# Two wide cross-attentions: the low-half probability pass with full 128-column weights in place of half-array pairs

### What does this kernel compute?

```python
def _L2_xattn_ref(x, context, Wq, Wk, Wv, Wo, bo):
    q = (x @ Wq).reshape(b, n, h, d).transpose(0, 2, 1, 3)
    k = (context @ Wk).reshape(b, -1, h, d).transpose(0, 2, 1, 3)
    v = (context @ Wv).reshape(b, -1, h, d).transpose(0, 2, 1, 3)
    attn = jax.nn.softmax(jnp.einsum('bhid,bhjd->bhij', q, k) * d ** (-0.5), axis=-1)
    out = jnp.einsum('bhij,bhjd->bhid', attn, v)
    return out.transpose(0, 2, 1, 3).reshape(b, n, h * d) @ Wo + bo
```

### Which lines change?

`attend_low` issues, for each of the 8 key tiles, one full matmul into z1 and one full matmul into z2 with all of columns 128 to 255, as `attend_high` does for z2. The eight half-array matmuls of a pass (four pairs) become eight full ones. The number of instructions on TensorE stays the same: 16 matmuls with 16 weight loads in each of the 64 passes. The product of the low probabilities with the low context of the last 64 channels is now added too. Waits, semaphores and all other engines are as before.

```diff
-                    for n in range(4):
-                        for m in (n, n + 4):
-                            hi = 0 if m < 4 else 256
-                            PE.matmul(bank(4 + g % 2, 256), CN[:, b * KT + m, hi:hi + 128], l_[:, m, :, :],
-                                      start=False, stop=m == 7)
-                        for e, m in ((0, n), (1, n + 4)):
-                            ins = PE.matmul(bank(4 + g % 2, 256, rows=half(e), at=256),
-                                            CN[:, b * KT + m, 128 + 64 * e:192 + 64 * e], l_[:, m, :, :],
-                                            start=False, stop=n == 3, skip_group_check=True)
+                    z1, z2 = bank(4 + g % 2, 256), bank(4 + g % 2, 256, at=256)
+                    for n in range(KT):
+                        kt = b * KT + n
+                        hi = 0 if n < 4 else 256
+                        PE.matmul(z1, CN[:, kt, hi:hi + 128], l_[:, n, :, :], start=False, stop=n == KT - 1)
+                        ins = PE.matmul(z2, CN[:, kt, 128:256], l_[:, n, :, :], start=False, stop=n == KT - 1,
+                                        skip_group_check=True)
                     ins.then_inc(xa_Z, 1)
```

### What did one profiled run look like?

The page is one execution under the profiler, slowest core; times in us unless marked ns, Lnnn a source line. Parts: engine busy times, 40 slices in busy tenths (PEclk is TensorE's granted clock), DMA queues, the critical chain, the costliest instruction groups (busy, mean ns, idle before and its releaser), DMA issues.

```text
span 1697.1 us, 22614 instructions
## 1 busy us (share of the span) xinstructions
PE 1439.9 (85%) x9148; PEld 886.4 (52%) x9148; DVE 877.0 (52%) x1631; ACT 644.0 (38%) x890; POOL 115.8 (7%) x76
## 2 busy tenths in 40 slices
PE   5967578899999998786889999999846788886975
PEld 3556367355555556564845555555532555554543
DVE  5545421466566552434246566565266766664434
ACT  4502011355555551110135555555112556453202
POOL 0000000000000000000000000000030434230000
PEclk9975589899999999785789999999965999897985
DMA  5210126255565665001225565556400232230000
GB/s 198 79 50 1 49 99 248 35 107 102 107 106 100 105 109 171 1 0 75 100 44 100 106 106 100 106 106 110 121 25 25 77 103 95 87 126 11 1 0 13
DMA packets 283976, 140.22 MB, mean 83 GB/s; under 512 B 271840, under 2 KB 271840, under 8 KB 277472
## 3 DMA queue, kind: packets, MB, share of 16 engines
q1 hardware_dynamic: 283872, 138.77, 34.0%
HBM read 71.10 MB, written 0.52 MB: 42 GB/s over the span
## 4 chain that ended last, share of the span: by engine, by line
PE 74%; DVE 14%; issue 6%; ACT 3%; POOL 2%; DMA 1%; POOLq 0%; SPq 0%; ACTq 0%; DVEq 0%; PEldq 0%; PEld 0%
PE ps L226 28%; PE ps L1595 5%; PE ps L1559 4%; PE ps L1581 4%; PE ps L1598 3%; PE ps L1582 3%; PE ps L1583 3%; PE ps L1561 3%; PE ps L1560 3%; PE ps L1562 3%; PE ps L1566 2%; PE ps L1522 2%; PE ps L1542 2%; PE ps L1613 2%; PE ps L1619 2%
## 5 line engine op out<-in xcount | busy, mean ns | idle before, releaser
L885 DVE TENSOR_REDUCE wk<-ps 128x1 f32<-128x1024 f32 x128 | 156.8, 1225 | 233.0 <-PE ps L1566 233.0
L545 ACT ACTIVATE wk<-ps,wk 128x1024 f32<-128x1024 f32 x128 | 142.7, 1115 | 237.9 <-DVE wk L885 237.9
L226 PE MATMUL ps<-ring,wk 128*128 128x256 f16 (+2 forms) x1032 | 169.4, 318 | 36.8 <-DVE wk L1411 32.1
L226 PE MATMUL ps<-wk,ring 128*128 128x512 f16 (+4 forms) x896 | 188.2, 364 | 9.7 <-ACT wk L710 2.4
L226 PEld LDWEIGHTS ps<-ring,wk 128*128 128x128 f16 (+2 forms) x1032 | 126.8, 129 | 81.5 <-DVE wk L1411 38.7
L554 ACT ACTIVATE wk<-wk 128x1024 f16<-128x1024 f32 x128 | 146.9, 1148 | 53.6 <-DVE wk L892 53.6
L900 DVE SCALAR_TENSOR_TENSOR wk<-wk 128x1024 f16<-128x1024 f32 x128 | 163.4, 1277 | 2.4 <-ACT wk L554 2.4
L226 PEld LDWEIGHTS ps<-wk,ring 128*128 128x128 f32 (+1 forms) x896 | 110.4, 167 | 64.7 <-issue 26.3
L226 PE MATMUL ps<-wk 16*64 16x64 f32 (+7 forms) x1012 | 89.5, 287 | 25.4 <-DVE wk L1372 11.1
L463 POOL TENSOR_TENSOR rstd<-rstd,cst 128x4 f32<-128x4 f32 x13 | 13.1, 1010 | 1372.4 <-DVE rstd L841 1372.4
L1559 PE MATMUL ps<-ctx_T,ring 128*128 128x512 f16 x256 | 97.7, 382 | 3.6 <-DVE ring L881 3.0
(11 more groups left out here) (293 smaller groups left out, 2322.4 us busy)
## 6 DMA issues: line engine op xcount, KB each, us to landing
ring<-units SPq DMA_DIRECT2D x50, 1024.0 KB, 5.7
ring<-context SPq DMA_DIRECT2D x16, 384.0 KB, 3.9
wk<-context SPq DMA_DIRECT2D x16, 384.0 KB, 3.2
ring<-wk SPq DMA_TRANSPOSE x120, 3.1
ring<-units SPq DMA_DIRECT2D x2, 768.0 KB, 6.5
xn<-wk SPq DMA_TRANSPOSE x64, 3.1
xnT<-wk SPq DMA_TRANSPOSE x64, 3.1
cst<-consts SPq DMA_DIRECT2D x1, 912.5 KB, 5.2
```

Source lines behind the costliest of these rows:

```text
L226: return PE.matmul(out, lhsT, rhs, start=start, stop=stop)
L545: ACTE.activation(WXP[:, t % 2, :], bank(2 * (t % 2), 1024), ACT.Exp, bias=WNM[:, t % 4:t % 4 + 1], accum_out=WRS[:, t % 4:t % 4 + 1]).the ...
L885: DVE.tensor_reduce(WNM[:, t % 4:t % 4 + 1], bank(2 * (t % 2), 1024), X, ALU.max, negate=True).then_inc(xa_max, 1)
```

### What were the times without the change?

| what | value |
|---|---|
| median of 3 runs | 1697.69 us (1694.96 to 1699.32) |
| the profiled execution's own time | 1698.85 us |
| its span | 1697.1 us |
| mean granted TensorE clock over the span | 0.881 |
| PE busy, share of the span | 85% |
| DVE, ACT, POOL busy | 52%, 38%, 7% |

### What was predicted before the run?

TensorE, without idle time at full clock in the attending stretches, was taken as the bound; savings of 10.2, 8.9, 3.7 and 1.8 us, together 24.6, from the median 1697.69 gave 1673 us, range 1666 to 1681.

### Did it help?

Run time went down by 1.3%.

The changed kernel takes 1675.01 us (median of four runs, 1672.52 to 1676.64) against 1697.55 us for the kernel before on the same chip: ratio 0.987, 95% interval [0.9858, 0.9882]. That is 22.5 us less (20 to 24 by the interval). It was faster, as forecast, and 2 us from the predicted 1673.

What follows compares the result with a forecast made beforehand.

Steps and rivals of the forecast that it cites:

- TensorE is the bound there, at full clock: Two stretches with all attending passes: PE busy 323.79 of 324.10 and 323.69 of 324.00 us, granted clock 1.00.
- the sum: Saving over 64 low passes, by what follows: scores 10.2, keys 8.9, heads 3.7, output projection 1.8, together 24.6 us.
- The price of a full matmul, and the ends: New low pass: 16 matmuls at 0.1096 us, 1.75 us to scores, 1.85 to keys and to heads.
- The assumption that heads pay the same switch as a pair: Low pass into float32 heads: the 0.10 us gap ahead of a pair applies; 3.7 us saved in 14 passes.
- the rival by which the gap at the end vanishes: Keys and heads start without a switch, every pass falls to 1.75: saving 28.3 us, 1669 us, chance 0.07.
- The split of a pair's 0.34 us: Old low pass: 0.14 us for a pair's two matmuls, 0.10 for the switch to halves, another 0.10 back.
- Spare time: Softmax and DMA transpose chains back to TensorE: tightest the high transpose, 1.8 us spare before, 1.4 after.
- That the gaps would stay: Rival, low pass: gaps around a pair remain in each round, 28 us slower, 1726 us, chance 0.02.

Runs made afterwards that it cites:

- the run again: The changed kernel measured once more on one chip, nothing altered: 1674.83 us against 1698.25 us for the kernel before, ratio 0.9863.
- the run without z2: Against the changed kernel, the low pass leaves out its z2 matmuls and keeps eight full matmuls: 1622.56 us, ratio 0.9562.
- the pairs first: Against the kernel before, half-array pairs kept, but all four issued ahead of the eight full matmuls of a low pass: 1653.75 us, ratio 0.9743.
- the pairs last: Against the kernel before, half-array pairs kept, but all four issued behind the eight full matmuls of a low pass: 1657.21 us, ratio 0.9756.

### Why was the prediction right?

*TensorE is the bound there, at full clock.* Right. From the start of the first high pass of a layer to the start of the last is 313.9 us before; with the change it is 302.8 and 302.2 us, 11.1 and 11.6 less; with the pass behind the last high pass, 0.46 us in each layer, that is 23.7 us. No other engine took over. The medians lie 22.5 us apart, 2 less than the sum, of which the heads and, in the profiled execution, the wait below make up 1.3.

*The price of a full matmul, and the ends.* Right to 0.01 us: 1.75 to scores (forecast 1.75), 1.85 to keys and 1.85 to heads (1.85 both). The assumption that heads pay the same switch as a pair holds, and the rival by which the gap at the end vanishes falls. The split of a pair's 0.34 us was read wrongly, 0.14 for the pair where the runs show 0.11 and the rest with the switch; the sum needed only the whole, so this cost nothing here. One small thing was not in the sum: heads themselves last 1.88 us behind a full matmul (378.07 to 379.95), where they ran from 382.43 to 384.26, 1.83, behind a pair. The 0.05 us, 14 times, is 0.7 us.

*Spare time.* Right in sum, but for this change I named the wrong place. I took the high transposes as the nearest. The one wait that the change brought is behind the loop, where the last but one low pass has no scores ahead of it. PE's timeline and its waits in the changed kernel:

```profile
626.18 0.27 PE L1596 MATMUL ps<-ring,ctx_keys 128*128 128x256 f16 x1 [0.40 <-DMA ring<-wk]
```

```profile
PE ps L1596 <- DMA ring<-wk: 0.4, 1, 0.4
```

Its transpose was issued at 621.69, 4.49 us earlier. Before, the same pass (639.14) began 4.41 us after that issue, without a wait. This transpose landed 4.4 us after its issue, against the 3.1 us of the high ones' median. In the second layer of the same execution the pass began 3.94 us after the issue and had no wait; in the run again the first layer's pass came 0.31 us behind the matmul ahead of it instead of 0.11, the second layer's without a gap. It is worth half a microsecond, and only now and then. The high transposes do come next where the passes are shorter still: in the run without z2, and once each with the pairs first and the pairs last, where one landed 4.6 us after its issue and left TensorE idle for 0.43 and 0.40 us ahead of a high pass.

*The rivals.* That the gaps would stay was excluded by the new pass itself, 0.11 us at every step. The rule of the Trainium skill that spoke for it ("TensorE: Matmul & The Clock Gate", Part 3) turned out right for what it is about: four pairs in a row took 0.46 us, little more than four full matmuls (0.44), as it says of packed tiles. The trace differs where pairs alternate with full matmuls, and that was the case here. Another page ("TensorEngine Tiling (Array Packing)", Tiling Modes, Key Properties) states that a change of the tiling mode drains the engine; a gap of 0.10 us at each change fits that, though no run here shows that it is a drain and not the late weight load.

*The profiled executions.* They lie 26.3 us apart (1698.85 and 1672.52), more than the sum. The first high pass, with nothing changed ahead of it, began at 334.47 before and at 332.05 with the change, and between 330.20 and 334.42 in the other runs; the granted clock of the first 80 us was 0.96 where it began late and 0.98 where early. The 2.4 us are chance, and the medians show the effect better.

### What carries over to other kernels?

In this kernel two half-array matmuls ran side by side in the time of one, but each change between full array and halves cost about 0.1 us, as much as a whole matmul of 256 columns. So set pairs in a row, and next to other half-array work; one pair between full matmuls was dearer than two full ones (0.34 against 0.22 us), and four in a row were cheaper than eight. The change here was right about the symptom, and the order of the pass was worth twice as much: 42 us instead of 22.

### What I had not expected

From row halves (L1566) to column halves (L1599) takes 0.32 us, the same as from row halves to the full array: going straight from one kind of halves to the other costs one switch and not two. And the first pair behind a switch takes 0.13 us where the next take 0.11; a lone half or a single pair always is such a first one, which makes its way back look dearer (0.12 us over the stream) than it is behind a row of pairs (0.10).
